# Pair scores of nine of 48 group members made from scaled weights instead of pair products

**Trace summary.** The page is one execution under the profiler, slowest core; times in us unless marked ns, Lnnn a source line. Parts: engine busy times, 40 slices in busy tenths (PEclk is TensorE's granted clock), DMA queues, the critical chain, the costliest instruction groups (busy, mean ns, idle before and its releaser), DMA issues.

```text
span 851.2 us, 25734 instructions
## 1 busy us (share of the span) xinstructions
PE 736.3 (86%) x9672; PEld 320.2 (38%) x9672; DVE 837.8 (98%) x302; ACT 715.7 (84%) x2573; POOL 794.2 (93%) x464
## 2 busy tenths in 40 slices
PE   4989898899898898898998888988989989988985
PEld 1334334344343343333443343433433333334432
DVE  6999999999999999999999999999999999999997
ACT  4889879888888888898897888888898887879994
POOL 7899999999999999999999999999999999999995
PEclk9999999999999999999999999999999999999998
DMA  3112212112112211211212112121122114412111
GB/s 44 37 36 40 37 32 41 36 30 41 39 30 39 41 30 37 41 32 37 39 34 37 36 37 37 32 41 36 30 43 37 31 38 121 114 37 42 32 27 51
DMA packets 21010, 34.76 MB, mean 41 GB/s; under 512 B 13116, under 2 KB 13360, under 8 KB 20992
## 3 DMA queue, kind: packets, MB, share of 16 engines
q0 software_dynamic: 9216, 25.37, 16.9%
q1 hardware_dynamic: 11776, 9.19, 3.6%
HBM read 29.99 MB, written 4.48 MB: 40 GB/s over the span
## 4 chain that ended last, share of the span: by engine, by line
DVE 58%; issue 29%; POOL 10%; PE 2%; DVEq 1%; DMA 1%; ACT 0%; POOLq 0%; ACTq 0%
DVE pairs L405 57%; POOL pairs L304 7%; POOL gathered L286 2%; POOL pairs L308 1%; PE score L492 1%; DVEq L177 0%; DMA gathered<-in_table_dram,soon_idx 0%; PE members L458 0%; DVEq L399 0%; DMA raw_soon<-in_r_group_dram 0%; POOL group_of L338 0%; ACT hidden L610 0%; POOL oct_of L340 0%; PE score L479 0%; ACT all_gates L598 0%
## 5 line engine op out<-in xcount | busy, mean ns | idle before, releaser
L405 DVE TENSOR_TENSOR pairs<-members,ringed 128x3312 f32<-128x3312 f32 (+3 forms) x256 | 823.9, 3298 | 0.3 <-ACT ringed L570 0.3
L492 PE MATMUL score<-pairs,weights 128*32 128x376 f32 x6144 | 539.8, 501 | 4.5 <-DVE pairs L405 3.3
L304 POOL TENSOR_TENSOR pairs<-ringed 128x2208 f32<-128x2208 f32 (+2 forms) x128 | 531.1, 4149 | 4.4 <-PE score L492 1.7
L580 ACT ACTIVATE pairs<-ringed 128x47 f32<-128x47 f32 (+1 forms) x2048 | 472.3, 326 | 0.0
L492 PEld LDWEIGHTS score<-pairs,weights 128*32 128x32 f32 x6144 | 185.8, 113 | 279.7 <-issue 229.7
L610 ACT ACTIVATE hidden<-score,bias 128x1128 f32<-128x1128 f32 x127 | 152.6, 1202 | 113.1 <-PE score L492 113.1
L286 POOL DMA_INDIRECT gathered<-in_table_dram,person_idx x186 | 180.5, 971 | 38.5 <-issue 35.4
L458 PE MATMUL members<-ident,gathered 128*128 128x128 f32 (+1 forms) x512 | 129.4, 305 | 83.6 <-DVE pairs L405 77.4
L458 PEld LDWEIGHTS members<-ident,gathered 128*128 128x128 f32 (+1 forms) x512 | 71.1, 139 | 179.3 <-issue 128.7
L479 PE MATMUL score<-hidden,gate_w 128*32 128x94 f32 x2976 | 73.0, 246 | 13.2 <-ACT hidden L610 9.2
L479 PEld LDWEIGHTS score<-hidden,gate_w 128*32 128x32 f32 x2976 | 59.9, 110 | 55.4 <-ACT hidden L610 54.6
(11 more groups left out here) (68 smaller groups left out, 29.6 us busy)
## 6 DMA issues: line engine op xcount, KB each, us to landing
gate_rows<-gates SPq DMA_DIRECT2D x372, 5.9 KB
gathered<-in_table_dram,person_idx POOLq DMA_INDIRECT x186, 3.5
sum_rows<-hidden SPq DMA_DIRECT2D x124, 17.6 KB
all_gates<-gate_rows SPq DMA_DIRECT2D x1, 1692.0 KB, 7.5
all_sums<-sum_rows SPq DMA_DIRECT2D x1, 1692.0 KB, 13.4
all_gates<-gate_rows SPq DMA_DIRECT2D x1, 493.5 KB, 4.6
all_sums<-sum_rows SPq DMA_DIRECT2D x1, 493.5 KB, 5.5
last_sums<-hidden SPq DMA_DIRECT2D x12, 5.9 KB
```

The lines of the kernel that those rows point to most:

```text
L304: nc.gpsimd.tensor_tensor(rows_of(q % 2, k0, ROWS + 1 - k0), repeated(ringed[:, q, :, LEAD:G], ROWS + 1 - k0), ring_from(q, k0, ROWS + 1 - ...
L405: nc.vector.tensor_tensor(rows_of(q % 2, k0, nk), repeated(here[:, :, LEAD:G], nk), ring_from(q, k0, nk), ALU.mult).then_inc(done, 1)
L492: last = nc.tensor.matmul(score[CT * t:CT * (t + 1), q % 2, s, 0:width], weights[:, c, :], pairs[:, q % 2, c, t, s * SEG:s * SEG + width], ...
L580: last = nc.scalar.activation(pairs[:, q % 2, c, t, col:col + G - 1 - a], ringed[:, q, u, a + 1:G], ACT.Copy, scale=ringed[:, q, u, a:a + 1])
```

**Timings so far.**

| | before |
|---|---|
| time, median of three | 853.24 us |
| profiled execution, its own time | 852.95 us |
| its span | 851.2 us |
| VectorE busy | 837.8 us, 98% |
| GpSimd busy | 794.2 us, 93% |
| TensorE matmuls busy | 736.3 us, 86%, 9672 instructions |
| TensorE weight loads busy | 320.2 us, 38%, 9672 instructions |
| ScalarE busy | 715.7 us, 84% |
| mean granted clock | 0.965 |
| chain that ended last, by engine | VectorE 58%, issue 29%, GpSimd 10%, TensorE 2% |

**Computes.**

```python
v = person_embed[group]                          # 512 x 48 x 256
iu, ju = np.triu_indices(48, k=1)                # 1128 pairs
e = v[:, iu, :] * v[:, ju, :]
h = sigmoid(einsum('bpd,dh->bph', e, W1) + b1)   # 30 hidden units
a = sigmoid(einsum('bph,ho->bpo', h, W2) + b2)[..., 0]
a_hat = softmax(a, axis=1)
second = einsum('bpd,bp,d->b', e, a_hat, p)
y = sigmoid(first + second) * 2.0 - 1.0          # first: a sum of looked-up numbers
```

**Change tried.** Members 0 to 8 no longer have products with the later members. Instead, the weights are multiplied by such a member (one copy of the 32 columns for each of the nine members, four groups and two feature halves, `scaled_w`), and TensorE multiplies these by the later members in `ringed`. VectorE scales the weights for seven members, in two instructions a quad ahead of its rows; ScalarE does it for two, in place of its sixteen products. The ring is left with 39 members: 19 whole distances and no half row. VectorE makes 12 or 13 rows of 39 (10 first), GpSimd the others. A head's columns that cross a PSUM segment's border are made in two pieces.

```diff
-    XH = 0
+    XH = 7
     HEADS = 2
     LEAD = XH + HEADS
     RN = G - LEAD
     ROWS = (RN - 1) // 2
...
-    ROWS_DVE = (16, 17, 16, 17)
-    ROWS_DVE_LAST = (15, 15, 15, 15)
+    ROWS_DVE = (12, 13, 12, 12)
+    ROWS_DVE_LAST = (11, 11, 11, 11)
...
+        scaled_w = sb("scaled_w", [P, 2, CH, QB, LEAD, CT])
...
                     nc.gpsimd.tensor_tensor(rows_of(q % 2, k0, ROWS + 1 - k0),
                                             repeated(ringed[:, q, :, LEAD:G], ROWS + 1 - k0),
-                                            ring_from(q, k0, ROWS + 1 - k0), ALU.mult)
-                    half = pairs[:, q % 2, :, :, HALF_AT:HEADS_AT].rearrange("p c b i -> p (c b) i")
-                    nc.gpsimd.tensor_tensor(half, ringed[:, q, :, LEAD:LEAD + HALF],
-                                            ringed[:, q, :, LEAD + HALF:G], ALU.mult).then_inc(s_epool, 1)
+                                            ring_from(q, k0, ROWS + 1 - k0), ALU.mult).then_inc(s_epool, 1)
...
+                        for c in range(CH):
+                            head = here[:, c * QB:(c + 1) * QB, 0:XH]
+                            nc.vector.tensor_tensor(
+                                scaled_w[:, q % 2, c, :, 0:XH, :],
+                                bass.AP(head.tensor, head.offset, list(head.ap) + [[0, CT]]),
+                                bass.AP(weights[:, c, :].tensor, weights[:, c, :].offset,
+                                        [weights[:, c, :].ap[0], [0, QB], [0, XH], [1, CT]]), ALU.mult)
...
+                def make_head_scores(q, heads):
+                    for a in heads:
+                        at = X_AT + sum(G - 1 - b for b in range(a))
+                        end = at + G - 1 - a
+                        for s in range(at // SEG, (end - 1) // SEG + 1):
+                            lo, hi = max(at, s * SEG), min(end, (s + 1) * SEG)
+                            for c in range(CH):
+                                for t in range(QB):
+                                    last = nc.tensor.matmul(score[CT * t:CT * (t + 1), q % 2, s, lo - s * SEG:hi - s * SEG],
+                                                            scaled_w[:, q % 2, c, t, a, :],
+                                                            ringed[:, q, c * QB + t, a + 1 + lo - at:a + 1 + hi - at],
+                                                            start=(c == 0), stop=(c == CH - 1))
+                    return last
...
                         first = make_scores(q, 0)
-                        make_head_scores(q)
+                        make_head_scores(q, range(XH))
...
                         make_scores(q, 1)
                         pe.wait_ge(s_eact, quads_to(n, q))
-                        make_scores(q, 2).then_inc(s_score, 1)
+                        make_head_scores(q, range(XH, LEAD)).then_inc(s_score, 1)
...
-                                last = nc.scalar.activation(pairs[:, q % 2, c, t, col:col + G - 1 - a],
-                                                            ringed[:, q, u, a + 1:G], ACT.Copy,
-                                                            scale=ringed[:, q, u, a:a + 1])
-                        col += G - 1 - a
+                                last = nc.scalar.activation(scaled_w[:, q % 2, c, t, a, :], weights[:, c, :], ACT.Copy,
+                                                            scale=ringed[:, q, c * QB + t, a:a + 1])
```

More of the change, by code:

```diff
@@ L42, in group_scores_program @@
     HALF_AT = ROWS * RN
-    HEADS_AT = HALF_AT + HALF
-    X_AT = HEADS_AT + sum(G - 1 - XH - a for a in range(HEADS))
+    X_AT = HALF_AT + HALF
     RING = G + ROWS
@@ L75, in group_scores_program @@
     assert D == CH * P and PAIRS == SEGS * SEG and SEG <= 512 and GT * P == OB * G and 2 * QB * G == 3 * P and 1 + HID <= CT
-    assert STEPS * STEP_B == B and TILE_ROWS == STEPS * 2 * GT and X_AT + sum(G - 1 - a for a in range(XH)) == PAIRS
-    assert GATE_ROWS <= GATE_STRIDE and STEP_QUADS == 2 * PQ and 2 * SEG <= X_AT and SEG + QUARTER <= 512
+    assert STEPS * STEP_B == B and TILE_ROWS == STEPS * 2 * GT and X_AT + sum(G - 1 - a for a in range(LEAD)) == PAIRS
+    assert GATE_ROWS <= GATE_STRIDE and STEP_QUADS == 2 * PQ and SEG < X_AT and SEG + QUARTER <= 512
     assert ROWS_FIRST < min(ROWS_DVE + ROWS_DVE_LAST) and max(ROWS_DVE + ROWS_DVE_LAST) < ROWS
@@ L406, in step @@
                                                     ring_from(q, k0, nk), ALU.mult).then_inc(done, 1)
+                dve.wait_ge(s_scaled, 1)
                 steps(dve, step)
@@ L520, in step @@
                                     make_last_gates(earlier, s)
+                            pe.wait_ge(s_eact, quads_to(n, q))
+                            make_head_scores(q, range(XH, LEAD)).then_inc(s_last_score, 1)
                             pe.wait_ge(s_epool, quads_to(n, q))
-                            pe.wait_ge(s_eact, quads_to(n, q))
-                            make_scores(q, 2).then_inc(s_last_score, 1)
                             pe.wait_ge(s_edve, quads_to(n, q))
@@ L570, in ring_quad, with scale_weights @@
                     nc.scalar.copy(ringed[:, q, :, G:RING], here[:, :, LEAD:LEAD + ROWS]).then_inc(s_ringed, 1)
-                def head_rows(n, q):
+                def scale_weights(n, q):
                     act.wait_ge(s_ringed, quads_to(n, q))
-                    col = HEADS_AT
                     for a in range(XH, LEAD):
@@ L578, in head_rows @@
                             for t in range(QB):
-                                u = c * QB + t
-                                last = nc.scalar.activation(pairs[:, q % 2, c, t, col:col + G - 1 - a],
-                                                            ringed[:, q, u, a + 1:G], ACT.Copy,
-                                                            scale=ringed[:, q, u, a:a + 1])
-                        col += G - 1 - a
+                                last = nc.scalar.activation(scaled_w[:, q % 2, c, t, a, :], weights[:, c, :], ACT.Copy,
+                                                            scale=ringed[:, q, c * QB + t, a:a + 1])
                     last.then_inc(s_eact, 1)
@@ L587, in _ @@
                     ring_quad(0, q)
+                act.wait_ge(s_scaled, 1)
                 for q in range(2):
-                    head_rows(0, q)
-                act.wait_ge(s_scaled, 1)
+                    scale_weights(0, q)
                 def read_gates(n, h):
@@ L615, in step @@
                         if not beyond(n, q + 2):
-                            head_rows(*after)
+                            scale_weights(*after)
                 step(0)
```

**Estimate beforehand.** The prediction took VectorE to bound the kernel before; after the change, TensorE at 6.2 us a quad, with VectorE close at 6.1. 128 x 6.2 plus 27 and 2 us beside the span gave 823 us, range 803 to 885.

**After the run.** Run time went up by 29.8%.

The changed kernel takes 1112.11 us (median of four runs, 1103.69 to 1123.42) against 854.28 us before (median of four, 852.84 to 857.44): 1.298 times the time, 95% interval 1.288 to 1.308. One of the four runs (1123.42 us) counts as slow, and the ratios in this document are of fast runs alone, so they differ a little from those of the medians. The profiled execution has a span of 1106.7 us.

A forecast was written before the change was run, and what follows sets the result against it.

The forecast's parts named there:

- the sentence that gave TensorE 6.2 us a quad from the matmuls' columns alone: TensorE's work per quad including gates, transposes and slow-clock stretches: some 6.2 us, close to VectorE, with matmul cost proportional to columns.
- the prediction's sum: Whole kernel: 128 x 6.2 us a quad, plus 27 us and 2 us beside the span, 823 us.
- The named way to slower: TensorE's small matmuls: 3.2 us for 40 groups, 7.7 us a quad, about 1010 us; slower overall had chance 0.21.
- the 0.08 us of the 94 columns: TensorE's cost for a group of four 94-column matmuls, read from the profile rows before the change: 0.08 us.
- the estimate of 1.8 us for 40 groups: TensorE's small matmuls per quad: 1.3 us by columns without a floor, say 1.8 us with a little overhead.
- The floor of about 25 ns from start to start: TensorE's least matmul spacing per the skill, an estimated 4.0 us here; the prediction noted gate matmuls at 20 ns.
- VectorE's sum: VectorE's work per quad: rows 3.98 us plus two scalings 1.87 us, with four instructions 6.1 us.
- GpSimd's product: GpSimd's 6.75 rows per quad: about 4.3 us instead of some 4.7, staying just behind VectorE.

**Why the prediction was wrong.**

The forecast was 823 us (803 to 885), faster; measured were 1112.11 us.

The step that failed is the sentence that gave TensorE 6.2 us a quad from the matmuls' columns alone. It priced the work of the 160 small matmuls and put the way of their instructions to the engine at nothing. In its place a turn of TensorE's loop, four quads, took 34.2 us, 8.55 us a quad, which in the prediction's sum gives 1123 us. The main cause of the measured outcome is this: the nine members' small matmuls raise TensorE's loop body from 304 to 880 matmuls, each with a weight load; the body is no longer kept from turn to turn but fetched anew, and TensorE waits for its instructions, 215.6 us in all before matmuls that nothing else held up. The page of the kernel after shows 281 instruction packets of 16 KB where 7 were, 9.1 in a turn. Away from start and end there are 88 places where a matmul starts over 1 us after the one before, and at all 88 it starts 1.2 to 1.9 us after a packet has landed. With seven members in place of nine the body has 752 matmuls, 17 packets are fetched, such waits for instructions come to 9.6 us, and the kernel takes 858.16 us, the time before the change to within 0.7%.

Two parts of it can be told apart. With TensorE's steps written out and no jump at all the changed kernel took 956.02 us, and with five steps in a turn, 6 jumps in place of 30, 982.45 us (one run). So the jumps back are worth 156 us of the loss of 258; each brings about two packets beyond what the turn executes. Part of the 156 us is a lower clock after the waits: between the kernels with 30 jumps and with none TensorE's waits for instructions differ by 103 us (215.6 against 112.3), and its busy time for the same matmuls by 62 us (860.1 against 797.8), at a mean granted clock of 0.907 against 0.958; other waits are some 10 us shorter. The other 102 us stay in straight code: a packet of the small matmuls is used up in 1.4 us and the next comes 3.3 us after its forerunner at the earliest. Wide matmuls don't suffer from it: the kernel before with three steps in a turn, a body of 912 matmuls, fetched 92 packets and took 857.52 us (one run).

The Trainium skill (Runtime: NRT & Kernel Launch, "Instruction fetch mechanics") says that instructions are refilled in 16 KiB blocks and that a taken branch whose target is not in the current window of two such blocks "forces a DMA fetch of the target page before execution can continue". The packets of 16 KB and the 4.2 us at the jump agree; the window of two blocks does not, as bodies of 608 to 1504 instructions (304 to 752 matmuls with their loads), at 255 a packet 2.4 to 5.9 packets, made their jumps back with 7 to 17 packets in the whole run. It also gives TensorE room for 2048 instructions and calls a block's cost mostly hidden; here 1760 instructions a turn were not kept, and straight code waited 83 times for instructions, 1.4 us on average and 2.8 us at most.

The named way to slower, small groups that cost no less than the 0.08 us of the 94 columns, was not what happened, though its time of about 1010 us lay on the right side. (By its own terms, TensorE's 6.2 us less 1.8 plus 3.2 for the small groups, it makes 7.6 us a quad, not 7.7, and about 1002 us.) Undisturbed, 128 small matmuls took 1.43 us, 0.045 us a group of four, and the estimate of 1.8 us for 40 groups stands. The floor of about 25 ns from start to start that the Trainium skill (TensorE: Matmul & The Clock Gate, "Wait — 56ns, not 53.3ns?") states does not show either: these are 11 ns apart, over four column tiles.

VectorE's sum was nearly right: 6.1 us a quad were forecast, and its two scalings and rows took 801.8 us, 6.26 us a quad. GpSimd's product was forecast at 4.3 us and took 4.37 us. Both then stood waiting for TensorE, 290 and 299 us. The gain on VectorE was there, but it is small, and with seven members, where the body is kept, it did not shorten the kernel: VectorE is busy 94% of the span, and GpSimd, busy 796.7 us with 39.6 us more beside its gathers, is the one the others wait for. With nine members GpSimd's work is 44 us less (752.5 us), so this doesn't tell what a kept body with nine would take; it was not tried. The two kept variants, at 858.16 us with seven and 865.88 us with five, were not faster than the kernel before.

**What to carry to other kernels.**

Count the instructions of a loop body before making its matmuls smaller and more: a body that is kept and one that isn't can differ by 254 us of 1112, as here, with nearly the same work. The instruction queue's line of the page tells whether a body is kept: 7 to 17 packets here against 92 to 281. When it isn't kept, compare how long the engine works on one packet with how far apart packets come; idle time called "issue" at fixed places of the program, in the middle of like instructions, is the sign.

**What the runs showed of the hardware.**

Bodies of 304, 608, 624 and 752 matmuls, each with a load, were kept (7 to 17 packets in all); 880 and 912 were not. Between 752 and 880 lies the edge for this program.

A packet's own transfer took about 1.05 us (median 1.04 us in the kernel after, 1.07 in the one without a loop), yet packets never started closer than 3.29 us in straight code, and stalls ended 1.2 to 1.8 us after a landing. What fills the rest of that time the profile doesn't show, and it stays open.

The mean granted clock was 0.907 in the kernel after, with 215.6 us of TensorE's waits for instructions; 0.958 without the loop, with 112.3 us; 0.992 with seven members, with 9.6 us; and 0.965 in the kernel before, which had none of these but 77.4 us of TensorE's waits for VectorE's rows ahead of its transposes.
